# New step orders on four engines: VectorE's moments last in its step, the norm's logarithm ahead of the exp on ScalarE

**Profile.** One profiled execution on the slowest core, in us unless ns is written; L12 is line 12 of the kernel. 1 busy time (PEld: TensorE's weight loads), 2 busy tenths in 40 slices (PEclk: granted clock), 3 DMA queues, 4 the chain that ended last, 5 costly groups with the idle time before them and its releaser, 6 DMA issues.

```text
span 532.4 us, 12786 instructions
## 1 busy us (share of the span) xinstructions
PE 453.8 (85%) x3356; PEld 418.3 (79%) x3356; DVE 462.2 (87%) x1869; ACT 399.0 (75%) x1077; POOL 374.0 (70%) x403
## 2 busy tenths in 40 slices
PE   1279998988999998988988989998998898988994
PEld 0168888878988887888888878888888788887883
DVE  6558999997899998989989969999998899998784
ACT  0368888887688887888788858888888688887750
POOL 6777777777777777777777777777777777777100
PEclk9999999998899999999999979999999899999899
DMA  4633755757457567575575655665756557655422
GB/s 104 182 83 97 212 164 162 220 159 201 142 162 216 161 172 205 151 212 166 151 210 165 168 167 166 192 190 153 227 161 184 163 168 203 175 164 142 127 86 68
DMA packets 96586, 87.90 MB, mean 165 GB/s; under 512 B 39676, under 2 KB 90242, under 8 KB 96514
## 3 DMA queue, kind: packets, MB, share of 16 engines
q1 hardware_dynamic: 83106, 67.78, 43.0%
q0 software_dynamic: 12544, 19.29, 14.5%
q10 hardware_dynamic: 864, 0.00, 0.1%
HBM read 58.12 MB, written 28.90 MB: 163 GB/s over the span
## 4 chain that ended last, share of the span: by engine, by line
POOL 53%; issue 20%; DVE 9%; PE 8%; ACT 5%; DMA 3%; POOLq 0%; SPq 0%
POOL xs L314 27%; POOL xd L314 26%; ACT hb L336 3%; PE ps L453 3%; DMA xd<-in_x_dram,idx 3%; DVE ps L607 2%; DVE xw L614 2%; PE ps L403 1%; DVE zinv L603 1%; PE ps L412 1%; PE ps L456 1%; DVE stats L518 1%; PE ps L430 1%; ACT gap L364 1%; ACT lnv L324 0%
## 5 line engine op out<-in xcount | busy, mean ns | idle before, releaser
L314 POOL DMA_INDIRECT xs<-in_x_dram,idx x196 | 186.1, 949 | 60.7 <-issue 58.2
L314 POOL DMA_INDIRECT xd<-in_x_dram,idx x196 | 186.2, 950 | 59.8 <-issue 59.8
L453 PE MATMUL ps<-msgs,hot 128*128 128x104 f32 x1164 | 187.3, 285 | 29.9 <-DVE xw L614 25.1
L453 PEld LDWEIGHTS ps<-msgs,hot 128*128 128x128 f32 x1164 | 157.5, 197 | 42.5 <-issue 41.4
L412 PE MATMUL ps<-w_all,tT 97*128 97x96 f32 (+1 forms) x1176 | 172.5, 298 | 8.6 <-DVE msgs L586 7.5
L412 PEld LDWEIGHTS ps<-w_all,tT 97*128 97x128 f32 x1176 | 164.9, 197 | 13.1 <-issue 10.8
L345 ACT ACTIVATE tT<-ps 96x768 f32<-96x768 f32 x98 | 79.0, 806 | 49.6 <-PE ps L403 48.4
L403 PE MATMUL ps<-ident,hb 128*96 128x128 f32 x392 | 77.0, 292 | 18.4 <-ACT hb L336 13.4
L336 ACT ACTIVATE hb<-xs,nmr,rstd 128x96 f32<-128x96 f32 x196 | 79.5, 453 | 0.8 <-DVE nmr L559 0.8
L336 ACT ACTIVATE hb<-xd,nmr,rstd 128x96 f32<-128x96 f32 x196 | 79.5, 453 | 0.0
L456 PE MATMUL ps<-msgs,carry 128*128 128x104 f32 x384 | 76.2, 281 | 0.0
(11 more groups left out here) (91 smaller groups left out, 396.1 us busy)
## 6 DMA issues: line engine op xcount, KB each, us to landing
xw<-in_x_dram SPq DMA_DIRECT2D x196, 144.0 KB, 2.2
out_dram<-xw SPq DMA_DIRECT2D x196, 144.0 KB
ea<-in_edge_attr_dram SPq DMA_DIRECT2D x27, 336.0 KB
xs<-in_x_dram,idx POOLq DMA_INDIRECT x196
xd<-in_x_dram,idx POOLq DMA_INDIRECT x196
ea<-in_edge_attr_dram SPq DMA_DIRECT2D x1, 288.0 KB
erow<-in_src_dram SPq DMA_DIRECT2D x1, 49.0 KB
erow<-in_dst_dram SPq DMA_DIRECT2D x1, 49.0 KB
```

Of the source, the lines that this page charges most:

```text
L314: nc.gpsimd.indirect_dma_start(into[:, j % RING, k, :], None, x[:, :], bass.IndirectOffsetOnAxis(ap=which, axis=0),).then_inc(gathered[j % ...
L453: last = nc.tensor.matmul(to, which[:, s * P:(s + 1) * P], msgs[:, 2 * j + k, :], start=True, stop=not goes_on)
```

**Old kernel.**

- time, median of 3: 535.17 us
- the profiled execution: 534.31 us, span 532.4 us
- PE, DVE, ACT, POOL busy: 453.8, 462.2, 399.0, 374.0 us
- TensorE's mean granted clock: 0.978
- mean ns of times_q, times_e, head_sums, clips (DVE): 345, 296, 342, 187
- mean ns of exp of the scores, z_up (ACT): 212, 202
- mean ns of the four ops of halves, of spreads (DVE): 173, 171, 165, 161; 169

**Task.**

```python
h = relu(layernorm(x))
Q, K, V = (h @ Wq + bq), (h @ Wk + bk), (h @ Wv + bv)      # (N, 8, 12)
E = edge_attr @ We + be                                    # (25000, 8, 12)
score = exp(clip((K[src] * Q[dst] / sqrt(12) * E).sum(-1), -5, 5))
msg = V[src] * score
wV, Z = segment_sum(msg, dst, N), segment_sum(score, dst, N)
out = x + wV / (Z + 1e-6)
```

**Change tried.** Stages move between steps: z_up, z_inverse, means and finish of pair i-1 instead of i-2 stand in step i, moments of pair i+4 instead of i+5, messages of pair i instead of i-1. VectorE's step begins with the four score ops and ends with finish, moments, halves and spreads. ScalarE's step begins with turn and spread, then scores, onehots1, z_up, the four relu ops and queries. TensorE does the sums ahead of the projection. The accumulator outside the usual two banks is used for pair PR-2 instead of PR-3, and the last sums begin without the zero matmuls. (Left out below: the smaller `zero` tile, and its use in a branch that these inputs don't take.)

```diff
@@ -125,7 +125,7 @@
         ps = ctx.enter_context(nc.psum_tensor("ps", [P, 8, 512], f32))
 
         def acc(j):
-            lo = {PR - 3: 0, PR - 1: 2 + 2 * (PR % 2)}.get(j, 6)
+            lo = {PR - 2: 0, PR - 1: 2 + 2 * (PR % 2)}.get(j, 6)
             return ps[:, lo:lo + 2, :].rearrange("p b (q c) -> p (b q) c", c=P)[:, 0:2 * S, 0:C]
 
         def ps_p(b, lo, hi):
...
@@ -271,15 +271,14 @@
             edges(1)
             for j in range(PR):
                 at(fetch, j + AHEAD)
-                if j % EL == EL - 4 and (j + 11) // EL < LAPS:
-                    edges((j + 11) // EL)
+                if j % EL == EL - 3 and (j + 10) // EL < LAPS:
+                    edges((j + 10) // EL)
                 store(j, 0)
                 store(j, 1)
+            sp.wait_ge(flag, 1)
+            unfit = sp.value_load(bad[0:1, 0:1])
             for k in range(2):
                 sp.wait_ge(stored[k], 16 * PR)
-
-            sp.wait_ge(flag, 1)
-            unfit = sp.value_load(bad[0:1, 0:1])
             with sp.If(unfit != 0):
                 sp.sem_inc(fo_out, 16)
                 with sp.Fori(0, FTILES) as n:
...
@@ -379,15 +378,15 @@
                     act.dma_start(idx0[:, side, k, j:j + 1], a[lo:lo + P].unsqueeze(1)).then_inc(idx0_in[j], 16)
             nc.scalar.preload_act_table_set("natural_log_exp_and_others")
             act.wait_ge(blank, 2)
-            for i in range(-4, PR + 2):
-                at(z_up, i - 2)
-                at(turn, i + 2)
-                at(onehots1, i + 1)
+            for i in range(-3, PR + 1):
+                at(turn, i + 1)
+                group(spread, i + 2)
+                at(scores, i)
+                at(onehots1, i)
+                at(z_up, i - 1)
+                at(lambda j: relu(j, 0), i + 2)
+                at(lambda j: relu(j, 1), i + 2)
                 at(queries, i + 1)
-                at(scores, i)
-                at(lambda j: relu(j, 0), i + 3)
-                at(lambda j: relu(j, 1), i + 3)
-                group(spread, i + 4)
 
         @block.tensor
         def _(pe):
...
@@ -415,11 +414,9 @@
 
             def last_sums():
 
+
                 pe.wait_ge(msg_ok, PR - 1)
                 pe.wait_ge(last_ok, 1)
-                lo = 2 + 2 * (PR % 2)
-                for b in range(2):
-                    nc.tensor.matmul(ps[:, lo + b, :], ones[:, :], zero[:, :], start=True, stop=False)
                 for n in range(3):
                     if n == 2:
                         pe.wait_ge(msg_ok, PR)
...
@@ -429,7 +426,8 @@
                                 continue
                             last = nc.tensor.matmul(acc(PR - 1)[:, S * k + s, :],
                                                     hotf[:, 3 * k + n, s * P:(s + 1) * P], msgs[:, LAST[k][n], :],
-                                                    start=False, stop=n == 2 and S * k + s in (3, 2 * S - 1))
+                                                    start=n == 0 and S * k + s in (0, 4),
+                                                    stop=n == 2 and S * k + s in (3, 5))
                 last.then_inc(acc_ok, 1)
 
             def sums(j):
...
@@ -440,11 +438,11 @@
                 pe.wait_ge(msg_ok, j + 1)
                 pe.wait_ge(onehot_ok, j + 1)
                 pe.wait_ge(onehot1_ok, j + 1)
-                if j == PR - 3:
+                if j == PR - 2:
 
                     pe.wait_ge(t_ok, PR)
                 else:
-                    need(pe, rows_ok, j if j < PR - 3 else j - 1)
+                    need(pe, rows_ok, j)
                 for k in range(2):
                     for s in range(S):
                         to = acc(j)[:, S * k + s, :]
...
@@ -470,10 +468,10 @@
             nc.tensor.matmul(ps[:, 7, 0:1], ones[:, :], vsum[:, :], start=True, stop=True).then_inc(viol_sum, 1)
             pe.wait_ge(w_in, 128)
             pe.wait_ge(prep, 1)
-            for i in range(-2, PR + 1):
-                at(transposes, i + 2)
+            for i in range(-1, PR + 1):
+                at(transposes, i + 1)
+                at(sums, i - 1)
                 at(project, i + 1)
-                at(sums, i - 1)
 
             pe.wait_ge(flag, 1)
             unfit = pe.value_load(bad[0:1, 0:1])
...
@@ -615,22 +613,22 @@
 
             def work(i):
                 at(times_q, i)
-                at(messages, i - 1)
-                group(newton0, i + 3)
-                at(z_inverse, i - 2)
                 at(times_e, i)
-                at(means, i - 2)
-                group(newton1, i + 3)
-                at(finish, i - 2)
                 at(head_sums, i)
-                group(newton2, i + 3)
                 at(clips, i)
-                group(shifts, i + 3)
+                group(newton0, i + 2)
+                group(newton1, i + 2)
+                at(messages, i)
+                group(newton2, i + 2)
                 at(onehots, i)
-                at(lambda j: moments(j, 0), i + 5)
-                at(lambda j: moments(j, 1), i + 5)
-                group(halves, i + 4)
-                group(spreads, i + 4)
+                group(shifts, i + 2)
+                at(z_inverse, i - 1)
+                at(means, i - 1)
+                at(finish, i - 1)
+                at(lambda j: moments(j, 0), i + 4)
+                at(lambda j: moments(j, 1), i + 4)
+                group(halves, i + 3)
+                group(spreads, i + 3)
 
             V.memset(erow[96:PR, 0, 1, :], 0)
             V.memset(erow[96:PR, 1, 1, :], SKIP).then_inc(blank, 1)
...
@@ -701,12 +699,12 @@
             step(V.tensor_scalar(vio[:, 2, 0:B], vio[:, 2, 0:B], (0.5 * W - 0.5) ** 2, None, ALU.is_gt))
             V.tensor_reduce(vsum[:, :], vio[:, :, :].rearrange("p a t -> p (a t)"), AX, ALU.max).then_inc(viol_in, 1)
 
-            for i in range(-5, 0):
+            for i in range(-4, 0):
                 work(i)
-                if i == -5:
+                if i == -4:
                     dve.wait_ge(viol_sum, 1)
                     V.tensor_copy(bad[:, :], ps[:, 7, 0:1]).then_inc(prep, 1)
-            for i in range(PR + 2):
+            for i in range(PR + 1):
                 work(i)
                 if 1 <= i < 7:
                     last = last_onehot(i - 1)
```

More of the change, by code:

```diff
@@ L114, in gnn_edge_attention @@
         left = sb("left", [P, TILES])
-        zero = sb("zero", [P, 4 * P])
+        zero = sb("zero", [P, C])
         fhot = [sb(f"fhot{b}", [P, FG, FN]) for b in range(2)]
@@ L484, in _ @@
                     pe.wait_ge(facc_free, n + 1)
-                    nc.tensor.matmul(fsum, ones[:, 0:FN], zero[:, 0:C], start=True, stop=False)
+                    nc.tensor.matmul(fsum, ones[:, 0:FN], zero[:, :], start=True, stop=False)
                     with pe.Fori(0, TILES // (2 * FG)) as g:
@@ L493, in _ @@
                             last.then_inc(hot_free, 1)
-                    nc.tensor.matmul(fsum, ones[:, 0:FN], zero[:, 0:C], start=False, stop=True).then_inc(facc_ok, 1)
+                    nc.tensor.matmul(fsum, ones[:, 0:FN], zero[:, :], start=False, stop=True).then_inc(facc_ok, 1)
         @block.vector
```

**Outcome.** Run time went up by 14.5%.

| | before | after |
|---|---|---|
| time, median | 535.12 us (534.81 to 535.18, 4 runs) | 613.04 us (611.08 to 614.10, 4 runs) |
| span of the profiled execution | 532.4 us | 609.3 us |
| PE, DVE, ACT, POOL busy | 453.8, 462.2, 399.0, 374.0 us | 470.4, 511.7, 402.6, 374.3 us |
| TensorE's mean granted clock | 0.978 | 0.918 |

The ratio is 1.1448, 95% interval 1.1422 to 1.1475: slower, as forecast, but 23 us beyond the 590 us and outside the range of 568 to 606. Where a kernel's run took over 1.5% longer than its fastest, the ratio leaves it out; of the runs told here only one did, and it is named.

A forecast was written before the change was run, and what follows sets the result against it. The prediction took a closed chain over VectorE and ScalarE to bound the kernel: a start near 31 us, 96 steps at 5.72 us ending at 580, less 3, plus 2, plus 11, gives 590 us, range 568 to 606.

The forecast's parts named there:

- closed chain: VectorE and ScalarE, taking turns within a step: about 5.4 us, plus 0.65 every second step, mean 5.7 us.
- the gathers set the pace before: GpSimd before the change: one gather every 1.25 us, four a step, 5.0 us a step, 490 us for 392.
- About 9 us less of drain: End of the kernel: five VectorE steps instead of seven behind the last gather, about 9 us less.
- TensorE's 4.5 us of a step fit beneath it: TensorE in each step: its 4.5 us of work would fit beneath the 5.7 us of VectorE and ScalarE.
- The rest of the sum: Whole kernel: step 1 starts near 31 us, 96 steps at 5.72, less 3, plus 2, plus 11 at the end.
- A milder outcome: VectorE and ScalarE: ScalarE's part drops out, VectorE's exposed latencies remain, about 5.3 us a step, 552 us; no separate chance given.

**Why the direction was right and the size wrong.**

The main cause of the slowdown is a closed chain over VectorE and ScalarE that the new orders make, and that is longer than the time in which the gathers feed a step. VectorE does finish, moments, every second time halves and spreads, and the four score operations (times_q, times_e, head_sums, clips); then ScalarE does the exp, two one-hot operations and z_up; then VectorE z_inverse, means and finish again. With TensorE's clock held at 2.4 GHz by five extra transposes of a constant a step, and nothing else altered, this chain alone gives steps of 5.38 and 6.04 us in turn and 596.87 us, against 535.12 before, where steps came 4.96 us apart. With moments, halves and spreads moved to where VectorE waits for z_up, and not an operation more or less, the kernel took 559.92 us, 37 us less than with the extra transposes, both at a clock of 1.00 between 100 and 500 us.

The 97 distances between the first and the last z_inverse grew by 85.1 us. From the mean distances in four kernels (before 4.96, moments moved 5.28, extra transposes 5.69, changed 5.84):

| part of the growth | how | us |
|---|---|---|
| VectorE's own order, over the pace before | 97 x (5.281 - 4.961) | 31.0 |
| the turns that VectorE and ScalarE take, beyond that | 97 x (5.685 - 5.281) | 39.2 |
| TensorE at 1.2 GHz | 97 x (5.838 - 5.685) | 14.8 |

Point by point:

- That the gathers set the pace before: 392 gathers, one every 1.25 us, make 490 us, and the steps came 4.96 us apart. After, VectorE waited 5.1 us for gathers instead of 23.2, and GpSimd 28.7 us for free slots. Right.
- About 9 us less of drain, as VectorE would need five steps instead of seven behind the last gather: with the gathers no longer the bound, this can't be read at the end. The shallower pipeline's gain is there at the start. The first z_inverse begins at 36.44 instead of 44.26 us, 7.8 us earlier; the tail after the last one is 6.6 us instead of 6.9.
- A closed chain over VectorE and ScalarE of 5.4 us, 0.65 more in every second step, 5.7 on average: with the clock at 1.00 it measured 5.38 and 6.04, 5.69 on average. This term was right to within 0.03 us, with small errors that cancel inside it (times_e alone took 0.36 us on average instead of the 0.30 put in).
- "TensorE's 4.5 us of a step fit beneath it", beneath the closed chain: this is the step that failed. It holds at 2.4 GHz only. With steps longer than its work, TensorE waited 113.6 us for relu (82 times, up to 1.96 us between 100 and 500 us; before, 13.4 us in 15 times), and was granted 1.2 GHz in many stretches (mean 0.91 from 100 to 500 us, against 0.97 before). At that clock a second loop is the longer one: z_up, relu, transposes, sums, z_up. In one step it took 5.97 us (z_up at 302.85 and 308.82), where the chain without halves is 5.38; the 28 steps whose longest chain ran this way exceeded 5.38 by 14.3 us in all. In the kernel with five extra transposes, at the full clock, TensorE had finished its sums 4.4 us after z_up (302.24 to 306.66). Over the first 94 distances the steps exceeded 5.38 and 6.03 us by 18.6 us; with the clock held 3.8 of these stay. With the clock held the time fell by 16.2 us, from 613.04 to 596.87, which lies inside the forecast range of 568 to 606: this one term put the time outside.
- The rest of the sum: a start of step 1 near 31 us, 96 steps at 5.72 less 3 plus 2 (548.1 us), and 11 us behind them, 590.1 in all. In the profiled execution with the clock held (595.97 us) VectorE's step 1 started at 33.29 us, the 96 steps took 550.68 and what follows 12.0. That is 2.3, 2.6 and 1.0 us more, the whole of the 5.9; the median of this kernel, 596.87 us, is 0.9 above the profiled execution.
- A milder outcome had been named, about 552 us, if ScalarE's part drops out of the chain and VectorE's own latencies (about 5.3 us a step) remain: with z_up ahead of the one-hots, these a pair ahead, and the clock held, the kernel took 559.76 us, so VectorE's own order costs 5.30 us a step, as was estimated, and 8 us more in all.

Taking one-hots out of the way of z_up did not pay at once. With them last in the step the kernel took 626.41 us (median of four, one of them 645.76), since the sums then waited 65.4 us for them; with them last but a pair ahead it took 589.29 us, with TensorE's clock at 0.91; only with the clock held did it reach 559.76.

What stays open: that the lower clock comes from TensorE's idle gaps is shown in so far as filling them removed it, in two kernels; which gap brings about which fall is not, since one fell right behind a gap and another more than 1.5 us into the work. And how much of VectorE's own 5.3 us comes from dependent neighbours was not tried. It was read from distances (times_q to times_e, which waits for it, 0.38 us after; times_q to messages, which doesn't, 0.26 before) and from busy time: with the moments moved VectorE was busy for 498.0 us, against 462.2 before, with the same operations.

**What to carry to other kernels.**

When stages of a software pipeline are reordered, walk each pair of engines round in a circle: whatever stands between a stage and the stage that waits for it, in the order of either engine, is in the loop, whether data joins them or not; add the mean durations round it and compare with the present pace. Put independent work where an engine waits (moments before z_inverse: 53 us, 37 of them at an unchanged clock of TensorE) and not ahead of what the other engine waits for. And when another engine gets slower, price TensorE's loop at its lower clock too.

**What the runs showed of the hardware.**

- TensorE with more work made a faster kernel: five extra transposes a step (0.71 us) raised the granted clock from 0.91 to 1.00 between 100 and 500 us and took 16.2 us off; three a step took 29.5 us off another order (589.29 to 559.76).
- Busy share alone would have misled. From 100 to 500 us TensorE was busy for 321 us of 400 in the changed kernel, at clock 0.91, and for 331 us with the moments moved, at 1.00; part of the 321 is the lower clock itself. What differed was how the idle time lay: the longest wait of TensorE in this stretch was 1.96 us in the changed kernel and 0.76 us with the moments moved.
- The same operations in another order kept VectorE busy for 511.7 us instead of 462.2: times_e started 0.38 us behind the times_q that it waits for, where before the independent messages started 0.26 us behind times_q.
